# Output projection as three float16 products with its result added onto x by DMA, and the norm's small steps on GpSimd

### What does this kernel compute?

```python
x = x + 0.5 * ffn(layernorm(x))     # sum over 8 experts of (silu(n @ wg) * (n @ wu)) @ wd; FFN 512
x = x + attention(layernorm(x))     # below
x = x + 0.5 * ffn(layernorm(x))     # the same weights again

# attention: q, k, v = n @ Wq.T, n @ Wk.T, n @ Wv.T in 16 heads of 8
phi_q, phi_k = elu(q) + 1, elu(k) + 1
# step t:  S += phi_k[t] (x) v[t];  z += phi_k[t]
#          out[t] = (phi_q[t] @ S) / (sum(phi_q[t] * z) + 1e-5)
return out @ Wo.T + bo
```

### Which lines change?

The output projection of a block becomes three float16 products with Wo as the stationary operand. Wo is scaled and split like the other weights; the attention's output is split into halves that lie in the place of the reciprocal denominators. The result is transposed the other way round, so ScalarE evacuates it with scale and bias, VectorE transposes it in squares, and DMAs store it and add it onto x, as for the segments. The sum of the variance and epsilon and the shift of the norm go from VectorE to GpSimd, the epsilon of the denominators from VectorE to ScalarE. A norm begins 15 chunks ahead of its segment where it began 18 ahead. The scale of v moves into the evacuation of the projection.

```diff
-NORM_LEAD = 18
+NORM_LEAD = 15
         pool_at[t].append((of + "rstd", i))
-        t = vector(t + 2, of + "shift", i, 64)
-        t = max(t, normed[of])
+        t = max(t + 2, normed[of])
         for j in range(TT):
             act_at[t + j].append((of + "norm", TT * i + j))
...
-        recip = vector(vector(t + 6, "den", b, L + 64), "recip", b, 9 * P)
+        t = vector(t + 6, "den", b, L + 64)
+        act_at[t].append(("den_eps", b))
+        recip = vector(t + 1, "recip", b, 7 * P)
...
         t = gpsimd(t, "att_out", b, 2)
+        act_at[t].append(("out_hi", b))
+        t = free_next = gpsimd(t + 1, "out_lo", b, 2)
         for a in blocks_of(b):
-            t = take(t + 2, "wo", a, "att_resid")
+            t += 1
+            while t in held or t + 1 in held or any((t + 1 + k - LAG) % NC == 0 for k in range(-5, 6)):
+                t += 1
+            held[t] = held[t + 1] = ("wo", a)
+            pe_at[t].append(("wo", a))
+            act_at[t + 1].append(("wo_evac", a))
+            evacs.append((t + 1, "wo", a))
+            v = vector(t + 2, "wo_turn", a, T + 64)
+            sp_at[v].append(("wo_turn_out", a))
+            pool_at[v + 2].append(("att_resid", a))
...
                     elif kind == "wo":
-                        for t in range(TT):
-                            made = pe.matmul(misc_ps[:, cols(t, P)], num[:, cols(i % BB * TT + t, P)], watt_t[3][:, :],
-                                             start=True, stop=True)
-                        made.then_inc(sem("wo"), 1)
+                        j = cols(i % BB)
+                        pe.matmul(misc_ps[:, :], watt_hi[3][:, :], out_hi[:, j], start=True, stop=False)
+                        pe.matmul(misc_ps[:, :], watt_hi[3][:, :], out_lo[:, j], start=False, stop=False)
+                        pe.matmul(misc_ps[:, :], watt_lo[3][:, :], out_hi[:, j], start=False, stop=True
+                                  ).then_inc(sem("wo"), 1)
...
+                    elif kind == "out_hi":
+                        act.wait_ge(sem("att_out"), BB * (i + 1))
+                        act.activation(out_hi, num, ACT.Copy).then_inc(sem("out_hi"), 1)
+                    elif kind == "wo_evac":
...
+                        act.activation(down_sb[:, :], misc_ps[:, :], ACT.Identity, bias=bo_col, scale=out_unscale
+                                       ).then_inc(sem("wo_evac"), 1)
...
-                    elif kind == "att_resid":
-                        dve.wait_ge(sem("wo"), i + 1)
-                        dve.wait_ge(sem("x_bias"), i + 1)
-                        dve.tensor_tensor(x_flat(i), misc_ps[:, :], x_flat(i), ALU.add).then_inc(sem("att_resid"), 1)
...
-            def row_pow(k, done, value, out):
-                pool.wait_ge(sem(done), value)
-                pool.tensor_tensor(rstd[:, k, :], var_eps[:, k, :], minus_half[:, :], ALU.pow).then_inc(sem(out), 1)
+            def row_scale(k, of, i):
+                pool.wait_ge(sem(of + "mean_var"), i + 1)
+                pool.tensor_scalar(var_eps[:, k, :], mean_var[:, k, :, 1], LN_EPS, None, ALU.add).then_inc(sem("pool_step"), 1)
+                pool.tensor_scalar(shift[:, k, :], mean_var[:, k, :, 0], -1.0, None, ALU.mult)
+                chain["step"] += 1
+                pool.wait_ge(sem("pool_step"), chain["step"])
+                pool.tensor_tensor(rstd[:, k, :], var_eps[:, k, :], minus_half[:, :], ALU.pow).then_inc(sem("pool_step"), 1)
+                chain["step"] += 1
+                pool.wait_ge(sem("pool_step"), chain["step"])
+                pool.tensor_tensor(shift[:, k, :], shift[:, k, :], rstd[:, k, :], ALU.mult).then_inc(sem(of + "shift"), 1)
...
-                    elif kind == "x_bias":
-                        bias = bo_all[:, :].rearrange("p (a e) -> p a e", a=1).to_broadcast([P, TT, E])
-                        pool.tensor_tensor(x_block(i), x_block(i), bias, ALU.add).then_inc(sem("x_bias"), 1)
+                    elif kind == "att_resid":
+                        pool.wait_ge(sem("turn_out"), 16 * (P // Q32) * evac["wo", i])
+                        pool.dma_start(x_block(i), turn_d[NS + i, :, :].rearrange("(t p) e -> p t e", p=P), accum_op=ALU.add
+                                       ).then_inc(sem("att_resid"), 16)
+                    elif kind == "out_lo":
+                        pool.wait_ge(sem("out_hi"), i + 1)
+                        for j in range(BB):
+                            made = pool.tensor_tensor(out_lo[:, cols(j)], num[:, cols(j)], out_hi[:, cols(j)], ALU.subtract)
+                        made.then_inc(sem("out_lo"), 1)
```

More of the change, by code:

```diff
@@ L145, in layer_norm @@
         return t + 1
+    evacs = []
     def results(t, e):
+        evacs.append((t - 1, "down", e))
         t = vector(t, "turn", e, T + 64)
@@ L186, in macaron_program @@
         else:
+            evacs.append((NC * NS + LAG, "down", NS))
             t = take(NC * NS + LAG + 1, "out_T", NS, "resid")
@@ L193, in macaron_program @@
         act_at[t + 1].append(("watt_copy", i))
[L194 to L198, removed]
+        t = vector(t + 2, "watt_max", i, SPARE)
+        t = take(t + 1, "watt_spread", i, "watt_scale")
+        act_at[t + 3].append(("watt_hi", i))
+        vector(t + 4, "watt_lo", i, 256)
     def att_head(b, at):
@@ L203, in att_head @@
             t = layer_norm(max(at + 8 * j, NC * (seg_of[1, a] + 1) + LAG + TURNED), a, "att_")
-            gpsimd(t, "x_bias", a, 1)
             t = take(t + 4, "proj_k", a)
@@ L232, in att_head, with att_rounds @@
         return begin, z
-    def att_rounds(b, stored, t, before, rounds):
+    def att_rounds(b, stored, t, before, rounds, free):
         begin = v = max(stored + 2, rounds)
@@ L251, in att_rounds @@
                 v = vector(v, "kv_scan", BB * r + j, 2 * T + 64, True)
+            v = max(v, free)
             if (r + 1) % D:
@@ L264, in att_rounds @@
         t = gpsimd(t, "att_out", b, 2)
+        act_at[t].append(("out_hi", b))
+        t = free_next = gpsimd(t + 1, "out_lo", b, 2)
         for a in blocks_of(b):
-            t = take(t + 2, "wo", a, "att_resid")
-        assert t + 2 <= NC * seg_of[2, b * BB] - NORM_LEAD
-        return t, u
-    exp_at, heads, ends = [], [], (0, 0)
+            t += 1
[8 more added lines that the diff above has]
+            pool_at[v + 2].append(("att_resid", a))
+            assert v + 5 <= NC * seg_of[2, a] - NORM_LEAD
+            t += 4
+        return t, u, free_next
+    exp_at, heads, ends = [], [], (0, 0, 0)
     for b in range(B + 1):
@@ L291, in macaron_program @@
     consumer = {"out_T": "resid", "proj_k": "k_evac", "proj_q": "q_evac",
-                "proj_v": "v_evac", "wo": "att_resid", "watt_T": "watt_copy",
+                "proj_v": "v_evac", "wo": "wo_evac", "watt_T": "watt_copy",
                 "watt_spread": "watt_scale", "spread": "w_scale"}
@@ L296, in macaron_program @@
     turn = {use: i for i, use in enumerate(turns)}
+    evac = {(kind, i): n + 1 for n, (_, kind, i) in enumerate(sorted(evacs))}
     with ExitStack() as ctx:
@@ L319, in macaron_program @@
         v_T, rden, num = part["v_T"], part["rden"], part["num"]
+        out_half = rden.bitcast(F16)
+        out_hi, out_lo = out_half[:, 0:L], out_half[:, L:2 * L]
         def ring(name, i):
@@ L352, in macaron_program @@
         watt_t = [sb(f"w{w}_T", [P, P]) for w in "qkvo"]
-        watt_hi = [sb(f"w{w}_hi", [P, P], F16) for w in "qkv"]
-        watt_lo = [sb(f"w{w}_lo", [P, P], F16) for w in "qkv"]
-        bo_all = sb("bo_all", [P, P])
+        watt_hi = [sb(f"w{w}_hi", [P, P], F16) for w in "qkvo"]
+        watt_lo = [sb(f"w{w}_lo", [P, P], F16) for w in "qkvo"]
         den_all = sb("den_all", [P, HEADS * L // P])
@@ L366, in cells @@
         def cells(j, k, m=1):
[L367 to L374, removed]
+            return scal[:, 10 * j + k:10 * j + k + m]
+        amax_row, amax_all, pow2, scale, unscale = ([cells(j, k) for k in range(10)] for j in range(5))
+        G, U, DN, Q, K, V, O = (0, 2), (1, 3), (4, 5), 6, 7, 8, 9
+        h_first, h_scale, gu_unscale = [col(50), col(51)], [col(52), col(53)], [col(54), col(55)]
+        out_scale, out_rec, att_eps = [col(56), col(57), col(58)], col(59), col(60)
+        out_unscale, bo_col = col(61), col(62)
         def group(n):
@@ L389, in macaron_program @@
         term_d = nc.dram_tensor("term_scratch", (B, D, P, P), F32, kind="Internal").ap()
-        turn_d = nc.dram_tensor("turn_scratch", (NS, T, E), F32, kind="Internal").ap()
+        turn_d = nc.dram_tensor("turn_scratch", (NS + NB, T, E), F32, kind="Internal").ap()
         rden_d = nc.dram_tensor("rden_scratch", (B, HEADS, L), F32, kind="Internal").ap()
@@ L438, in load_x, with turn_out @@
                 sp.dma_start(x_block(blk), block_rows(x_rows, blk)).then_inc(sem(f"x_in{blk}"), 16)
+            def turn_out(kind, i, to):
+                sp.wait_ge(sem("turn"), evac[kind, i])
+                for k in range(P // Q32):
```

(114 more changed lines are left out.)

### What does the profiler show before the change?

One profiled execution on the slowest core, in us unless ns is written; L12 is line 12 of the kernel. 1 busy time (PEld: TensorE's weight loads), 2 busy tenths in 40 slices (PEclk: granted clock), 3 DMA queues, 4 the chain that ended last, 5 costly groups with the idle time before them and its releaser, 6 DMA issues.

```text
span 2068.8 us, 29459 instructions
## 1 busy us (share of the span) xinstructions
PE 2054.2 (99%) x9588; PEld 941.0 (45%) x9588; DVE 1683.4 (81%) x2832; ACT 1413.9 (68%) x2473; POOL 629.8 (30%) x533
## 2 busy tenths in 40 slices
PE   8999999999999999999999999999999999999999
PEld 5444444444444444444444444444444444444444
DVE  8777788879887978797889788978887888877776
ACT  7776767766776677667766776677667766666665
POOL 5411034333423242343234323442244135300000
PEclk9999999999999999999999999999999999999999
DMA  7101254343433434435335434452454445310100
GB/s 215 22 11 21 57 114 89 85 92 72 93 93 71 108 67 112 96 78 115 79 64 112 83 97 101 90 117 54 99 108 95 92 103 129 51 21 16 21 11 16
DMA packets 198746, 163.98 MB, mean 79 GB/s; under 512 B 122176, under 2 KB 168896, under 8 KB 198592
## 3 DMA queue, kind: packets, MB, share of 16 engines
q1 hardware_dynamic: 173632, 124.35, 25.1%
q0 software_dynamic: 24960, 37.75, 11.1%
HBM read 94.70 MB, written 25.69 MB: 58 GB/s over the span
## 4 chain that ended last, share of the span: by engine, by line
PE 91%; DVE 5%; issue 1%; ACT 1%; POOL 1%; DVEq 0%; ACTq 0%; POOLq 0%
PE bank L586 10%; PE bank L603 10%; PE bank L607 10%; PE bank L604 10%; PE bank L587 10%; PE bank L590 10%; PE bank L574 10%; PE bank L568 10%; PE bank L567 10%; DVE bank L896 1%; DVE h_lo L902 1%; ACT silu_sb L704 1%; POOL h_lo L1061 1%; PE bank L671 1%; PE bank L613 1%
## 5 line engine op out<-in xcount | busy, mean ns | idle before, releaser
L704 ACT ACTIVATE silu_sb<-bank,scal 128x512 f32<-128x512 f32 x1024 | 703.3, 687 | 558.5 <-PE bank L574 551.9
L896 DVE SCALAR_TENSOR_TENSOR bank<-silu_sb,scal,bank 128x512 f32<-128x512 f32 x992 | 742.8, 749 | 366.1 <-ACT silu_sb L704 358.8
L902 DVE TENSOR_TENSOR h_lo<-bank,h_hi 128x512 f16<-128x512 f32 x992 | 676.7, 682 | 0.1
L711 ACT ACTIVATE h_hi<-bank 128x512 f16<-128x512 f32 x992 | 586.9, 592 | 10.3 <-DVE bank L896 8.8
L586 PE MATMUL bank<-xn,wu_hi 128*128 128x512 f16 x1024 | 388.6, 380 | 4.6 <-DVE h_lo L902 3.5
L603 PE MATMUL bank<-h_hi,wd_hi 128*128 128x512 f16 x1024 | 388.4, 379 | 1.1 <-POOL h_lo L1061 0.7
L567 PE MATMUL bank<-xn,wg_hi 128*128 128x512 f16 x1024 | 388.4, 379 | 1.0 <-ACT wg_hi L694 0.9
L607 PE MATMUL bank<-h_hi,wd_lo 128*128 128x512 f16 x1024 | 388.4, 379 | 0.0
L587 PE MATMUL bank<-xn,wu_hi 128*128 128x512 f16 x1024 | 388.4, 379 | 0.0
L568 PE MATMUL bank<-xn,wg_hi 128*128 128x512 f16 x1024 | 388.4, 379 | 0.0
L604 PE MATMUL bank<-h_lo,wd_hi 128*128 128x512 f16 x1024 | 388.4, 379 | 0.0
(11 more groups left out here) (129 smaller groups left out, 1335.1 us busy)
## 6 DMA issues: line engine op xcount, KB each, us to landing
arena<-rep_scratch SPq DMA_DIRECT2D x128, 512.0 KB, 7.0
arena<-arena POOLq DMA_DIRECT2D x56, 512.0 KB, 4.8
turn_scratch<-turn_sb SPq DMA_DIRECT2D x128, 64.0 KB, 1.9
x_tok<-turn_scratch POOLq DMA_DIRECT2D x32, 256.0 KB, 4.8
rep_scratch<-arena SPq DMA_DIRECT2D x16, 512.0 KB, 2.7
x_tok<-in_L_attn_x SPq DMA_DIRECT2D x16, 256.0 KB, 5.5
term_scratch<-arena SPq DMA_DIRECT2D x8, 512.0 KB, 3.4
arena<-term_scratch SPq DMA_DIRECT2D x8, 512.0 KB, 4.1
```

The lines of the kernel that those rows point to most:

```text
L704: act.activation(silu_sb[:, n % 3, :], gate_ps[n % NG][:, :], ACT.Silu, scale=unscale[G[group(n)]]).then_inc(sem("silu"), 1)
L896: dve.scalar_tensor_tensor(up_ps[n % NUP][:, :] if n >= NC else h_sb(n), silu_sb[:, n % 3, :], (h_scale if n >= NC else h_first)[group(n)] ...
L902: dve.tensor_tensor(h_lo[:, n % NH, :], up_ps[n % NUP][:, :], h_hi[:, n % NH, :], ALU.subtract).then_inc(sem("h_lo"), 1)
```

### How long did it take before?

| what | value |
|---|---|
| median of 3 runs | 2070.45 us (2070.36 to 2071.19) |
| profiled execution / its span | 2070.55 us / 2068.8 us |
| TensorE (PE) busy | 2054.2 us (99%) |
| VectorE (DVE) busy | 1683.4 us (81%) |
| ScalarE (ACT) busy | 1413.9 us (68%) |
| GpSimd (POOL) busy | 629.8 us (30%) |
| chain that ended last | PE 91%, DVE 5%, issue 1%, ACT 1%, POOL 1% |
| granted TensorE clock | 1.00 in every stretch that was read |

### What did the forecast say?

TensorE was taken to bound the kernel where the change acts. Cheaper products (3.7 us) and VectorE's relief (perhaps 1 us) were set against 2070.5 us; the forecast was 2066.5 us, between 2063 and 2070.5 us.

### Faster or slower?

New time over old: 0.9956, so close to no change.

The kernel after the change takes 2061.4 us (2061.05 to 2061.82) against 2070.5 us, a ratio of 0.9956 with a 95% interval of 0.9943 to 0.9968. It is 9.1 us faster, where 4 us was forecast and 2063 us was the low end of the range. The profiled execution took 2061.43 us, its span 2059.6 us.

The account below looks back on a forecast made before the run.

Parts of the forecast that it names:

- The products: Output projection on TensorE: three float16 products at 0.65 us replace 0.89 us, saving 0.24 us in 16 blocks, 3.7 us net.
- The relief of VectorE: VectorE loses the shift and the add onto x, gains 16 transposes; late low halves ease, worth perhaps 1 us.
- The way to slower: GpSimd's four norm steps come too late for ScalarE's Silu; TensorE loses 9 us, ending at 2076 us; slower: chance 0.11.
- the rivals: Other explanation of the gain beside the products: later start of the norm and new places in the schedule; no chance given.
- The later start of the norm: Norm ahead of its segment: the prediction said its later start should stay hidden behind the segments; no size given.
- The longer way of the result onto x: Output projection's result on its way onto x: should stay hidden behind the segments; no size given.
- ScalarE's added work: ScalarE gains 16 evacuations and 8 splits, some 19 us spread over the kernel; can cost TensorE a few short waits.

### Why was the prediction wrong?

The main cause of the 9.1 us is less the cheaper products than the norm's two small steps. In the kernel before, moving the sum of variance and epsilon and the shift from VectorE to GpSimd, and nothing else, took the time from 2070.4 to 2065.2 us: 5.2 us. The cheaper output products are worth the other 3.7 us. The two add up to 2061.5 us; the whole change measured 2061.4. That they meet so closely is in part luck: the whole change also gains 0.85 us near 30 us that the move alone does not (third point below), and it loses 1.1 us more than the move alone in TensorE's late starts after 205 us (3.1 against 2.0 us; a late start is the distance from one product's start to the next, less the usual 0.216 us).

**The products: right.** The forecast of 0.24 us in each of 16 blocks, less 0.2 us for the scale of Wo, held. With four float32 products put back alone, the lag grew by 0.24 to 0.25 us at each projection, 3.9 us in all. The time rose from 2061.4 us to a median of 2067.35 us, 2065.3 us at the lowest. In the profiled execution, the slowest, one late DMA and the half clock behind it make 3.7 us of what is over; for the other executions this is not shown.

**The relief of VectorE, "perhaps 1 us": the step that failed.** It took VectorE's loss of the shift (15.3 us) and of the add onto x (10.9 us) as an easing of the late low halves, 3.5 us of TensorE's waits, and put that at about 1 us without working it out. The norm's two steps alone, moved to GpSimd, gave 5.2 us. Three things were missed.

First, the shift was a hand-off in mid-chunk. ScalarE came to the norm ahead of VectorE, waited 1.0 to 2.2 us in 42 of 48 norms, 66.4 us in all, and so made the next Silu late. With the steps on GpSimd this sank to 8.8 us. When ScalarE was made to wait for VectorE's place again, without any instruction on VectorE, 1.5 us of the 5.2 came back.

Second, the time of the small steps on VectorE counts in that path, though 0.15 us seems nothing beside a chunk of 1.94 us. By subtraction the other 3.7 us of those 5.2 go with having them there: VectorE's shift and sum took 24.2 us in all. In the kernel before, a shift written as four short instructions, 0.57 us in every norm and 11.9 us more in all, made the time 4.1 us longer.

Third, the view of waits understated the loss. TensorE's starts came late by 6.5 us between 205 and 2000 us, of which the view showed little over half, since a product's recorded 0.38 us overlaps the next. The whole change took 3.4 us of these away and 1.9 us between 20 and 80 us. About 0.85 us of the latter is not from the norm. There VectorE's scale of the second weights, one instruction of two columns, took 1.11 us and ended with a GpSimd product (first two rows, of the kernel before). The change also writes this step by columns, an edit that the diff shown does not include, and beside the same product the two instructions took 0.21 us together (last two rows, of the kernel after).

```diff
-                dve.tensor_scalar(cells(4, k, m), cells(2, k, m), 2.0 ** -MIN_EXP, 2.0 ** -W_EXP, ALU.max, ALU.mult
-                                  ).then_inc(sem("scale_step"), 1)
+                for j in range(k, k + m):
+                    made = dve.tensor_scalar(unscale[j], pow2[j], 2.0 ** -MIN_EXP, 2.0 ** -W_EXP, ALU.max, ALU.mult)
+                made.then_inc(sem("scale_step"), 1)
```

```profile
29.39 1.15 POOL L1061 TENSOR_TENSOR h_lo<-arena,h_hi 128x512 f16<-128x512 f32 x1 [0.38 <-ACT h_hi L711]
29.46 1.11 DVE L860 TENSOR_SCALAR scal<-scal 128x2 f32<-128x2 f32 x1
...
29.65 1.15 POOL L1107 TENSOR_TENSOR h_lo<-arena,h_hi 128x512 f16<-128x512 f32 x1 [0.38 <-ACT h_hi L742]
29.77 0.21 DVE L898 TENSOR_SCALAR scal<-scal 128x1 f32<-128x1 f32 x2
```

No run made this edit alone. But the three kernels that have it start TensorE's next product 0.19 us late there, and the five that do not have it 1.04 us late, whether they came to this point earlier or later.

**The way to slower: it did not come.** GpSimd's four dependent steps were feared to be late for ScalarE, at a cost of 9 us. They end in time: ScalarE's wait ahead of the norm fell to 9.6 us in the kernel after. In the later schedule of the change, the same steps put back on VectorE made it 2076.7 us, so there the move was worth 15.3 us.

**What the rivals were worth.** The later start of the norm alone changed nothing that can be measured (2071.1 us, ratio 0.9994 to 1.0012). The longer way of the result onto x stayed hidden: all of TensorE's late starts of the kernel after between 205 and 2000 us were released by a low half of VectorE, none by a DMA. ScalarE's added work did cost one short wait: until 847.5 us it stood 2.17 us for the attention's output before its split, and TensorE lost 0.78 us. The forecast of 2066.5 us leaves 0.7 us for this without naming it, as 3.7 and 1 us off 2070.5 make 2065.8.

**What stays open.** In the kernel before, 13 of 48 shifts took over twice their usual 0.15 us. All 13 ended within 0.04 us of the end of a GpSimd instruction: the shift at 567.61 us ended at 568.45, and GpSimd's product at 568.44. The Trainium skill has this in its page SBUF — State Buffer, section Who interferes with whom: a VectorE instruction with two inputs in SBUF contends with a GpSimd instruction that reads SBUF, and the later one blocks. The trace agrees for these 13. The shift written by columns, with one input and a scalar operand, never took longer than 0.214 us per instruction. But that form was slower as a whole, so how much of these 3.7 us is the standing (the time for which a shift was held behind GpSimd) and how much the instructions themselves is not settled. An estimate from the late starts behind five long shifts, 2.6 us in the kernel before and 0.8 us with the shift by columns, puts the standing at about 1.8 us.

### What carries over to other kernels?

A tiny instruction that one engine makes and another consumes in mid-stream is not priced by its own busy time (here 15.3 us). Look in the groups for a large idle time of the consumer that one small producer ends (66.4 us ahead of ScalarE's norm), and give that step to an engine that is done with it well ahead. That idle time says where to look, but it is not the price either. When it fell from 66.4 to 54.4 us, with the steps on GpSimd and ScalarE made to wait for VectorE's place, the kernel gained 3.7 us; when it fell on to 8.8 us without that wait, only 1.5 us more. So a wait of about 1 us in most norms was nearly free, and the last 12 us of waiting, together with the two instructions' own time on VectorE, were dear. Only a run of the move alone gave the price. On an engine whose records overlap, add up the distances between starts: the idle time shown was little over half of what was lost.

### What did the runs show of the hardware that was not expected?

A waiting VectorE instruction can stand for several GpSimd instructions in a row. With the shift on VectorE in the new schedule, one stood 4.69 us while GpSimd ran four 512-column products, and these took 3.01 and 2.98 us per pair where 2.49 is usual.

GpSimd suffers too: its power of -0.5 took 1346 ns on average in the kernel before, and 1042 ns with all four steps on GpSimd. In the kernel before 20 of 48 took 1.39 to 1.96 us, and all but one of these began while VectorE ran a two-input instruction in SBUF, mostly a prefix sum; the others took 1.01 to 1.04 us. With four steps on GpSimd it is the first, the sum, that stands: 484 ns on average in the kernel after, up to 1.11 us, where 0.23 us is usual.

One input alone did not keep a VectorE instruction from standing: the scale of 128x2 float32 took 1.11 us beside a GpSimd product, and two of 128x1 took 0.21 us.

After a wait of 3.0 us for a DMA, TensorE came back at a granted clock of 0.50, which is its level of 1.2 GHz, for 2.6 us; starts lay 0.43 us apart. That was the kernel with the float32 products put back. A wait of 3.8 us for VectorE, in the new schedule with the norm steps back on VectorE, was followed by a granted clock of 1.00. The DMA that was waited for in the first case, a transpose of the normed tokens, landed after 14.9 us at the most, against a median of 3.1 us. The longest in the kernel after, 11.1 us, came without a wait of TensorE for it.
